# A shared MLP moved from the last stage to the scatter stage, beside an earlier and finer loading of x

## What was changed

x arrives in four groups of eight tiles rather than two of sixteen, half of the loads issued by SyncE and half by ScalarE, ahead of the small constants; statistics of the next group come before the normalisation of the current one. The squares for the key norms move from VectorE to ScalarE, and the rest of the key norms on VectorE (the reciprocal and the product kn) stands ahead of the routing instead of behind it; the division of the routing weights moves behind the slot owners. On TensorE the shared MLP is no longer part of the pass: one tile goes with each of the 15 steps of the first quarter of the solve, and 17 follow it, all ahead of the second quarter and the slots. ScalarE copies the sums (x plus MLP) back into the tile xs, and GpSimd adds the bias to xs in eight pieces within the slot stage. The pass reads xs where it read psS. The hidden tiles of the shared MLP share their memory with the pass's tiles UX and gy.

```diff
+NG = 4
+GT = NT // NG
...
+        def load_x(eng, n, b):
+            eng.dma_start(xs[b * TS:(b + 1) * TS, n * GT:(n + 1) * GT, :],
+                          x[b, n * L // NG:(n + 1) * L // NG].rearrange("(i q) d -> q i d", q=TS)).then_inc(x_in[n], 16)
...
@@ SyncE
-            sp.dma_start(lam_sb[:, :], head_col(lam)).then_inc(head_in, 16)
-            for n in range(2):
-                for b in range(B):
...
+            for n in range(NG):
+                for b in range(B // 2):
+                    load_x(sp, n, b)
...
@@ GpSimd
-            g.tensor_tensor(xs[:, :, :], xs[:, :, :], onb_sb[:, :].unsqueeze(1).to_broadcast([P, NT, D]),
-                            ALU.add).then_inc(xs_made, 1)
...
+            def finish_xs():
+                pool.wait_ge(const_in[1], 32)
+                pool.wait_ge(xs_shared, NT // 4)
+                for n in range(NT // 4):
+                    tiles4 = slice(4 * n, 4 * n + 4)
+                    g.tensor_tensor(xs[:, tiles4, :], xs[:, tiles4, :], onb_sb[:, :].unsqueeze(1).to_broadcast([P, 4, D]),
+                                    ALU.add).then_inc(xs_made, 1)
+                for u in range(2):
+                    g.memset(UX[u], 0.0).then_inc(ux_zero, 1)
...
-            solve_and_slots(pool, solve, lambda t0, j: None)
+            solve_and_slots(pool, solve, lambda t0, j: finish_xs() if j == 9 and isinstance(t0, int) and t0 == 0 else None)
...
@@ ScalarE
+            def squares(n):
+                act.wait_ge(xn_made, n + 1)
+                act.wait_ge(xna_made, n + 1)
+                nc.scalar.activation(tmp[:, n * GT * D:(n + 1) * GT * D], flat(xn[:, n * GT:(n + 1) * GT, :]),
+                                     ACT.Square).then_inc(sq_made, 1)
...
+            for n in range(NG):
+                if n + 1 < NG:
+                    deviations(n + 1)
+                    normalise(n + 1)
+                squares(n)
+                for g in range(2 * n, 2 * n + 2):
+                    out_of_ps(g)
...
+            def shared(i):
+                act.wait_ge(sh_ps, i + 1)
+                if i >= 2:
+                    act.wait_ge(sh_made, i - 1)
+                nc.scalar.activation(shr[i % 2], psSH[i % 2], ACT.Relu).then_inc(sh_relu, 1)
+                act.wait_ge(sh_relu, i + 1)
+                if i >= 2:
+                    act.wait_ge(sy_ps, i - 1)
+                nc.scalar.activation(shs[i % 2], shr[i % 2], ACT.Square).then_inc(sh_made, 1)
+
+            def shared_out(n):
+                act.wait_ge(sy_ps, 4 * n + 4)
+                nc.scalar.copy(flat(xs[:, 4 * n:4 * n + 4, :]), psS).then_inc(xs_shared, 1)
...
@@ VectorE
-            v.tensor_tensor(tmp[:, :], flat(xn[:, :, :]), flat(xn[:, :, :]), ALU.mult).then_inc(sq_made, 1)
-            dve.wait_ge(sq_made, 1)
+            dve.wait_ge(sq_made, NG)
             v.tensor_reduce(ks[:, 1, :], tmp[:, :].rearrange("p (i k) -> p i k", k=HD), AX.X, ALU.add).then_inc(sq_made, 1)
...
+            dve.wait_ge(sd_made, NG + 1)
+            link(v.reciprocal(ks[:, 0, :], ks[:, 1, :]))
+            knv = kn[:, :, :].rearrange("p i (h k) -> p (i h) k", k=HD)
+            v.tensor_tensor(knv, xn[:, :, :].rearrange("p i (h k) -> p (i h) k", k=HD),
+                            ks[:, 0, :].unsqueeze(2).to_broadcast([P, NT * H, HD]), ALU.mult).then_inc(kn_made, 1)
...
-                dve.wait_ge(sy_ps, i + 1)
-                v.scalar_tensor_tensor(acc, gy[u][0][:, :], wgt[:, 0, bass.ds(i, 1)], psS[u],
+                v.scalar_tensor_tensor(acc, gy[u][0], wgt[:, 0, bass.ds(i, 1)], tile_of(xs, i),
                                        ALU.mult, ALU.add).then_inc(pass_c, 1)
...
@@ TensorE
-            solve_and_slots(pe, solve, slot)
+            def shared_up(i):
+                if i == 0:
+                    pe.wait_ge(shared_in, 32)
+                    pe.wait_ge(stat_made, NT // 4)
+                    pe.wait_ge(keyw_moved, 2)
+                if i >= 2:
+                    pe.wait_ge(sh_relu, i - 1)
+                for f in range(FC):
+                    ins = mm(psSH[i % 2][:, f * P:f * P + P], sfc_sb[:, f * P:f * P + P], xnT[:, i, :], start=True, stop=True)
+                ins.then_inc(sh_ps, 1)
+
+            def shared_down(i):
+                if i % 4 == 0 and i:
+                    pe.wait_ge(xs_shared, i // 4)
+                to = psS[:, i % 4 * D:(i % 4 + 1) * D]
+                mm(to, ident[:, :], xs[:, i, :], start=True, stop=False)
+                pe.wait_ge(sh_made, i + 1)
+                for f in range(FC):
+                    ins = mm(to, shs[i % 2][:, f * P:f * P + P], spj_sb[:, f, :], start=False, stop=(f == FC - 1))
+                ins.then_inc(sy_ps, 1)
+
+            shared_up(0)
+            for i in range(TB - 1):
+                solve(0, i)
+                shared_up(i + 1)
+                shared_down(i)
+            for i in range(TB - 1, NT):
+                if i + 1 < NT:
+                    shared_up(i + 1)
+                shared_down(i)
+
+            solve_and_slots(pe, lambda q, s: None if isinstance(q, int) and q == 0 else solve(q, s), slot)
...
@@ TensorE, the pass (pass_tile)
-                        if more:
-                            pe.wait_ge(sh_relu, i + 1)
-                            shared_up(i + 1, [0, 1])
                         pe.wait_ge(staged, i + 1)
-                    else:
-                        pe.wait_ge(sh_made, i + 1)
-                        shared_down(u, [0, 1])
...
-                    if r == 1:
-                        if more:
-                            g_start(i + 1, 1 - u)
-                        shared_down(u, [2, 3])
-                    else:
-                        if more:
-                            shared_up(i + 1, [2, 3])
+                    if r == 1 and more:
                         pe.wait_ge(t_read, i + 1)
-                        shared_start(i, u)
+                        g_start(i + 1, 1 - u)
```

More of the change, by code:

```diff
@@ L191, in build @@
         KS = [take(2) for _ in range(2)]
-        UX = [sb(f"UX{i}", [P, B, D]) for i in range(2)]
-        gy = [[sb(f"gy{i}{k}", [P, D]) for k in range(TOPK)] for i in range(2)]
+        sh = sb("sh", [P, 4, FF])
+        shr, shs = [sh[:, n, :] for n in range(2)], [sh[:, 2 + n, :] for n in range(2)]
+        UX = [sh[:, n, :].rearrange("p (b d) -> p b d", d=D) for n in range(2)]
+        gy = [[sh[:, 2 + i, k * D:(k + 1) * D] for k in range(TOPK)] for i in range(2)]
         acc = flat(take(1))
@@ L215, in build @@
         psR = bank(2)[:, 0:B * GW]
-        psSH, psS = bank(5), [bank(6 + n)[:, 0:D] for n in range(2)]
-        x_in, const_in = [sem(f"x_in{i}") for i in range(2)], [sem(f"const_in{i}") for i in range(2)]
+        psSH, psS = [bank(5), bank(6)], bank(7)
+        x_in, const_in = [sem(f"x_in{i}") for i in range(NG)], [sem(f"const_in{i}") for i in range(2)]
         w_in, head_in = sem("w_in"), sem("head_in")
@@ L223, in build @@
         stats_made, sq_made, var_made, sd_made = sem("stats_made"), sem("sq_made"), sem("var_made"), sem("sd_made")
-        scale_made, xna_made, xs_made = sem("scale_made"), sem("xna_made"), sem("xs_made")
+        scale_made, xna_made, xs_made, xs_shared = sem("scale_made"), sem("xna_made"), sem("xs_made"), sem("xs_shared")
         fac_ps, fac_read = sem("fac_ps"), sem("fac_read")
@@ L291, in _ @@
                 sp.sem_inc(s_, 16)
-            sp.dma_start(lam_sb[:, :], head_col(lam)).then_inc(head_in, 16)
-            sp.dma_start(eta_sb[:, :], head_col(eta)).then_inc(head_in, 16)
-            sp.dma_start(knw_sb[:, :], knw.rearrange("(o k) -> o k", o=1).to_broadcast([H, HD])).then_inc(const_in[0], 16)
-            for n in range(2):
-                for b in range(B):
-                    sp.dma_start(xs[b * TS:(b + 1) * TS, n * NT // 2:(n + 1) * NT // 2, :],
-                                 x[b, n * L // 2:(n + 1) * L // 2].rearrange("(i q) d -> q i d", q=TS)).then_inc(x_in[n], 16)
+            for n in range(NG):
+                for b in range(B // 2):
+                    load_x(sp, n, b)
             sp.dma_start(rw_sb[:, :], rwT).then_inc(w_in, 16)
             sp.dma_start(w_sb[:, :], wT).then_inc(w_in, 16)
[L302 to L305, removed]
             sp.wait_ge(zeros_made, 1)
@@ L313, in _ @@
                 sp.dma_start(all_slots[:, at:at + m], zeros[:, 0:m]).then_inc(cleared, 16)
+            sp.dma_start(lam_sb[:, :], head_col(lam)).then_inc(head_in, 16)
+            sp.dma_start(eta_sb[:, :], head_col(eta)).then_inc(head_in, 16)
+            sp.dma_start(knw_sb[:, :], knw.rearrange("(o k) -> o k", o=1).to_broadcast([H, HD])).then_inc(const_in[0], 16)
+            sp.dma_start(onw_sb[:, :], onw.rearrange("(o k) -> o k", o=1).to_broadcast([P, D])).then_inc(const_in[1], 16)
+            sp.dma_start(onb_sb[:, :], onb.rearrange("(o k) -> o k", o=1).to_broadcast([P, D])).then_inc(const_in[1], 16)
+            sp.dma_start(sfc_sb[:, :], sfcT).then_inc(shared_in, 16)
```

(93 more changed lines are left out.)

## What the kernel has to compute

```python
xn = _layernorm(x)                       # over the 128 columns
# attention part
static = xn @ W.T
k = q = _rmsnorm(xn per head, k_norm_w)  # the key norms
per step: S = lam*S; S += beta * k (x) (v - k^T S); o = q^T S     # v = -static
attn = _layernorm(static + o, o_norm_w, o_norm_b)
# mixture of experts
probs = softmax(xn @ router_w.T); top 2, weights divided by their sum
moe = sum over the 2 experts e of weight * square(relu(xn @ w_fc[e].T)) @ w_proj[e].T
shared = square(relu(xn @ shared_fc.T)) @ shared_proj.T
out = x + attn + moe + shared
```

## The kernel as it stood

| | |
|---|---|
| median of 3 runs | 530.59 us (529.03 to 532.38) |
| profiled execution, span | 530.1 us |
| busy: PE, DVE, ACT, POOL | 427.3, 382.5, 258.3, 251.7 us |
| first statistics of x start | 13.07 us |
| scatter, first to last indirect DMA | 64.89 to 158.9 us |
| 100 to 120 us: PE and DVE busy, granted clock | 16.43 and 19.30 of 20 us, 0.58 |
| 120 to 140 us | 9.44 and 18.93 of 20 us, 0.50 |
| 180 to 220 us (slots) | 40.00 and 25.21 of 40 us, 1.00 |
| 380 to 420 us (pass) | 40.00 and 34.15 of 40 us, 1.00 |

### Its profile

The page is one execution under the profiler, slowest core; times in us unless marked ns, Lnnn a source line. Parts: engine busy times, 40 slices in busy tenths (PEclk is TensorE's granted clock), DMA queues, the critical chain, the costliest instruction groups (busy, mean ns, idle before and its releaser), DMA issues.

```text
span 530.1 us, 13627 instructions
## 1 busy us (share of the span) xinstructions
PE 427.3 (81%) x3799; PEld 337.3 (64%) x3800; DVE 382.5 (72%) x880; ACT 258.3 (49%) x663; POOL 251.7 (47%) x290
## 2 busy tenths in 40 slices
PE   0383375895108999979999899989999999999994
PEld 0383132562105989969897699887777777777772
DVE  0968885799604556786577866567888888888886
ACT  2342079000003666736675366676656566565652
POOL 5054087778775222422215231235656565656561
PEclk9999878755557999989999899999999999999998
DMA  6960011113111555525545255541111111111111
GB/s 112 362 273 1 0 40 45 45 46 119 50 50 58 171 161 168 165 79 159 175 155 175 64 177 164 163 144 37 35 40 35 40 37 38 41 34 42 32 44 27
DMA packets 48618, 50.36 MB, mean 95 GB/s; under 512 B 8528, under 2 KB 36048, under 8 KB 48208
## 3 DMA queue, kind: packets, MB, share of 16 engines
q1 hardware_dynamic: 44496, 41.64, 25.5%
q0 software_dynamic: 4096, 8.40, 5.1%
HBM read 34.02 MB, written 15.99 MB: 94 GB/s over the span
## 4 chain that ended last, share of the span: by engine, by line
PE 63%; POOL 15%; DVE 10%; issue 5%; ACT 3%; DMA 2%; SPq 1%; DVEq 0%; ACTq 0%; POOLq 0%
POOL slot_x L403 14%; PE ps L1004 11%; PE ps L1034 11%; PE ps L1055 8%; PE ps L988 7%; PE ps L1067 6%; PE ps L1081 6%; PE ps L1102 4%; PE ps L1087 3%; PE ps L1048 2%; DMA xs<-x 2%; PE ps L1000 2%; DVE tmp L797 1%; PE ps L1062 1%; ACT xn L475 1%
## 5 line engine op out<-in xcount | busy, mean ns | idle before, releaser
L791 DVE TENSOR_TENSOR tmp<-ps,GY 128x1920 f32<-128x1920 f32 (+14 forms) x60 | 73.5, 1225 | 78.5 <-PE ps L988 74.2
L415 POOL TENSOR_TENSOR KP<-KT 128x960 f32 (+29 forms) x45 | 57.9, 1290 | 132.5 <-PE ps L988 132.3
L988 PE MATMUL ps<-KP,headsum 128*128 128x512 f32 (+7 forms) x176 | 77.6, 559 | 44.1 <-POOL KP L415 23.4
L403 POOL DMA_INDIRECT slot_x<-xn,pos x64 | 74.8, 1169 | 38.3 <-issue 19.2
L1004 PE MATMUL ps<-xn,ksq 128*128 128x128 f32 x584 | 78.6, 279 | 0.0
L1034 PE MATMUL ps<-pj_sb,xn 128*128 x576 | 77.6, 278 | 0.0
L988 PEld LDWEIGHTS ps<-KP,headsum 128*128 128x128 f32 x176 | 33.1, 220 | 68.3 <-POOL KP L415 27.2
L1004 PEld LDWEIGHTS ps<-xn,ksq 128*128 128x128 f32 x584 | 72.5, 196 | 4.5 <-issue 3.1
L797 DVE SCALAR_TENSOR_TENSOR tmp<-tmp,powr 128x1792 f32<-128x1792 f32 (+13 forms) x56 | 73.9, 1319 | 1.6
L431 POOL DMA_INDIRECT gy<-slot_y,ix x64 | 62.7, 980 | 19.3 <-issue 10.1
L516 ACT COPY xn<-ps 128x128 f32<-128x128 f32 x74 | 19.7, 267 | 105.0 <-PE ps L1000 104.9
(11 more groups left out here) (143 smaller groups left out, 650.0 us busy)
## 6 DMA issues: line engine op xcount, KB each, us to landing
ksq<-fcT SPq DMA_DIRECT2D x76, 256.0 KB, 2.8
xn<-slot_x SPq DMA_DIRECT2D x76, 64.0 KB, 2.2
slot_y<-xn SPq DMA_DIRECT2D x72, 64.0 KB, 2.5
slot_x<-KT SPq DMA_DIRECT2D x2, 2048.0 KB, 11.6
xs<-x SPq DMA_DIRECT2D x8, 256.0 KB, 7.5
pj_sb<-pjT SPq DMA_DIRECT2D x1, 2048.0 KB, 18.8
out<-tmp SPq DMA_DIRECT2D x128, 16.0 KB, 1.4
slot_x<-xn,pos POOLq DMA_INDIRECT x64, 2.2
```

The lines of the kernel that those rows point to most:

```text
L403: g.indirect_dma_start(out=slot_x, out_offset=bass.IndirectOffsetOnAxis(ap=pos[:, i, k:k + 1], axis=0), in_=xn[:, i, :], in_offset=None).t ...
L415: g.tensor_tensor(kp_of(s), KT[:, s + 1:TB, cols], KT[:, s:s + 1, cols].to_broadcast([P, n, QB]), ALU.mult).then_inc(kp_made, 1)
L791: v.tensor_tensor(prod[:, 0:n] if s else gathered, gram.to_broadcast([P, n, 2, QB]), GY[:, s:s + 1, :, cols].to_broadcast([P, n, 2, QB]), ...
L988: ins = mm(gram_of(s)[:, t * QB:(t + m) * QB], headsum[:, :], flat(kp_of(s)[:, t:t + m, :]), start=True, stop=True)
```

## Measured

The kernel now needs 6.0% more time.

The changed kernel takes 562.6 us (median of 4 runs, 562.28 to 562.85) against 531.5 us before: a ratio of 1.060, 95% interval 1.0557 to 1.0643. Its profiled execution has a span of 560.9 us against 530.1, so 30.8 us have to be found.

What follows compares the result with a forecast made beforehand. It took GpSimd's scatter, then TensorE in the slots, then a VectorE and TensorE loop in the pass as bounds. 530.6 + 13 - 4 gave 540 us, 8 in 10 between 516 and 566 us.

Steps and rivals of the forecast that it cites:

- Routing starts little earlier, about 5 us.: Ahead of the routing: a first quarter of x saves about 5 us, shifting the scatter and first quarter of the solve.
- TensorE owes 69 us of shared MLP before the slots, 17 tiles of it behind the solve, 37 us.: Before the slots: 32 tiles take 69 us; 15 fit into the solve's steps, 17 follow, moving the slots to 177 to 180 us.
- The 13 us of the forecast: Before the slots: the predicted net loss from the shared MLP standing there, about 13 us.
- The pass pays back 3 to 4 us.: In the pass: the VectorE and TensorE loop sets a tile's 5.2 us; 0.1 us off each tile, 3 to 4 us in all.
- The fall of the clock: In the pass: with gaps the granted clock might also fall, as to 0.50 at 120 to 140 us, adding 20 us or more.

## Afterwards

### Why the prediction had the direction right and the size wrong

The main cause of the 31 us: with the shared MLP gone from the pass, TensorE's granted clock fell from 1.00 to 0.50 for the whole pass, and the pass, a loop in which VectorE and TensorE wait for each other, grew by 23.0 us (165.2 to 188.2 us between the first and the last state product, TensorE's matmul at the head of each half tile). With unused matmuls put into the pass of the changed kernel the clock stayed at 1.00, the pass took 168.1 us and the kernel 545.0 instead of 562.6. Taken out of the kernel before, with nothing else moved, the same work left a pass of 187.6 us at a clock of 0.50 and a kernel of 552.5 us instead of 531.3. The other 8 us are the shared MLP ahead of the slots, which put the pass off by 15.0 us, less the 7.1 us that the rest of the change gained.

Point by point:

- *Routing starts little earlier, about 5 us.* Right for the start of the scatter, short for its end. With the shared MLP put back into the pass, the rest of the change brought the scatter's first issue from 64.9 to 60.5 us, the slots from 161.2 to 153.6 and the kernel to 524.1 us, 7 us less than before. The first statistics start at 5.3 us instead of 13.1, but the reciprocal (3.36 us) and the key product (4.42 us) stand ahead of the routing now. The other 3 us are the scatter itself, 89.8 us from first to last issue where it was 93.1. One of its DMA instructions took 4.33 us before, beside VectorE's key product, and the longest takes 2.07 us now that this product runs earlier; that the product held it up was not tried apart.
- *TensorE owes 69 us of shared MLP before the slots, 17 tiles of it behind the solve, 37 us.* Right in kind: the matmuls of the shared MLP stand back to back until the slots' first gram (the product that opens a step of the solve), 20 us after the scatter's end. The solve's last gram in this stage ended at 135.8 us, and the 17 tiles took the 36 us from there to 171.8. The size was off by the solve's end, put near 145 us in the kernel before and at 140 to 143 after the change. In the kernel before its last gram ended at 137.8 us and VectorE's last operation on it at 140.4; after, at 135.8 and 138.1. So the slots started 10.6 us later than before, not 16 to 19, and 7.9 us of it remained at the pass. The 13 us of the forecast is also less than its own terms make, 16 to 19 us less about 2 us for the slow first gram, which is 14 to 17.
- *The pass pays back 3 to 4 us.* This step failed: the pass grew by 23.0 us. The reading behind it was that VectorE's mask, the last state product and VectorE's copy, and not the shared matmuls in the gaps, set the 5.24 us of a tile. The traces fit it, but no run has a pass without other matmuls at full clock, so what taking them away would save by itself is not shown. The error was to price the pass at the old clock. The fall of the clock was named, at 20 us or more, but left out of the sum; it is what happened. That 562.6 us still lies between 516 and 566 us is owed to that one sentence and not to the terms that were added up. The sum with it is 530.6 + 13 + 23 = 567 us, and with the measured 7.9 it is 561.5.

How half a clock becomes 0.73 us of a tile (5.24 to 5.97) is read from the waits. From 400 to 500 us (engine and line, what it waited for, us in total, times, longest) VectorE's copy waited, in the trace before and in the one after:

```profile
DVE UX L826 <- PE ps L1081: 10.8, 38, 0.3
```

```profile
DVE sh L858 <- PE ps L1118: 17.4, 34, 0.5
...
PE ps L1133 <- DVE sh L858: 12.4, 34, 0.4
PE ps L1118 <- DVE R L865: 9.1, 17, 0.5
```

L826 and L858 are the copy, L1081 and L1118 the state product, L1133 the second product of the half tile, L865 the mask. Each half tile holds one such wait of the copy, 0.28 us before (10.8 over 38) and 0.51 after (17.4 over 34): 0.46 us of a tile. The rest lies around the second product of the half tile, 0.43 us for its eight records before and 0.65 after, behind which the mask now starts later. A busy share does not tell this: VectorE is busy for 77.9 of these 100 us and TensorE for 78.4, so neither looks like the limit, and the time lies in the hand-over between them.

Where the granted clock is concerned, the rows show this much. In the old pass TensorE was busy for 100.0 of 100 us at 1.00, that is 2.4 GHz. In the new one the clock fell to 0.50, 1.2 GHz, within the first tile, and it never rose again (window, its length, busy time and instructions of PE, PEld, DVE, ACT, POOL, granted clock, DMA share, GB/s):

```profile
361.00:364.00 3.00, 1.59 (x26) 1.29 (x24) 1.23 (x5) 2.75 (x9) 0.00 (x0) 1.00 0.65 196
364.00:367.00 3.00, 1.84 (x34) 1.00 (x24) 1.34 (x4) 0.70 (x3) 1.01 (x1) 0.60 0.06 20
367.00:370.00 3.00, 2.63 (x34) 1.50 (x27) 1.34 (x4) 1.25 (x6) 2.09 (x4) 0.50 0.16 44
```

TensorE's longest idle time here is 1.41 us, ahead of the first state product. The pass with unused matmuls begins with the same 1.41 us, and its records too cover 1.59 us of such a stretch (364 to 367 us); but they then cover all of the next 3 us, and the clock stays at 1.00. The Trainium skill, "TensorE: Matmul & The Clock Gate", section "What's actually happening", says that the throttled state is the default and that activity releases it. The filled pass agrees (1.00 with 256 matmuls more), and so does the solve, at 1.00 from 100 to 140 us once the shared MLP stood in its gaps. The Trainium skill, "TensorE: Matmul & The Clock Gate", section "A second HAM failure mode: psum-queue depth-cycling", tells of short idles between groups of matmuls that make the clock swing between its levels. Here it did not swing, it stayed at 0.50 to the end.

A small part of the pass is open: in the kernels whose pass reads xs in place of psS the mask starts 0.38 to 0.39 us after VectorE's second weighted sum, in those that read psS 0.27 us. That is 0.1 us of a tile, enough for the 2.9 us by which the filled pass (168.1 us) exceeds the old one. That it is their cause was not tried apart.

### What to carry to other kernels

Work of TensorE that waits for nobody may be what keeps its clock up beside a loop of short matmuls: before moving it, look at the granted clock in a stretch of the same kernel that is as thinly filled as the one left behind (here 0.58 and 0.50 in the solve), and price the remaining chain at that clock. A place where an engine seems idle is free only up to the moment at which the next stage could start: 20 us of the moved work stood behind the scatter's end. When one bundle of edits loses, put its largest move back alone: here the rest gained about 1% (ratio 0.9885, interval 0.9833 to 0.9937).

### What the runs showed of the hardware

In the pass without the shared MLP the granted clock stayed at 0.50, though none of TensorE's matmuls waited for VectorE for more than 0.54 us at a time from 400 to 500 us, and though TensorE's records cover 78 of those 100 us. With the same products and unused matmuls between them it stayed at 1.00, and the records cover all of the 100 us. The state product's records have a median of 421 ns at 0.50 and of 285 ns at 1.00. And more work made the kernel faster: 256 unused matmuls of 128x128 in the pass took 17.7 us off 562.6.
